# Late expert groups of a fused attention and mixture-of-experts kernel, taken by TensorE in seven pairs

## The chip, the core and the metric

The kernel runs on one core of a Trainium2 chip. The metric is the time of one execution on the device, in microseconds (us); the time before is the median of 3 runs.

## The reference, cut to what matters

For 2048 tokens of width 256 the reference computes a layer norm, windowed attention, and a mixture of 64 experts, of which each token takes 4, beside two shared experts:

```python
xn = _layernorm(x)
x = x + _L0_attn_ref(xn, ...) + _L0_ffn_ref(xn, ...)
# in _L0_ffn_ref
g = silu(einsum('nd,edf->nef', flat, wg))          # E = 64 experts, F = 64
u = einsum('nd,edf->nef', flat, wu)
routed = einsum('ne,nef,efd->nd', comb, g * u, wd) # comb: 4 of 64 per token
shared = einsum('nsh,shd->nd', silu(...) * ..., swd)
return routed + shared
```

## The kernel before, in words

The normed tokens are scattered by expert into rows of `xs_d`, so that each block of 128 rows belongs to one expert at most. There are 127 blocks (`NBLK`), in 32 groups of four (`GS`, `NGRP`). Which expert a block has is known only at run time: `wslice` holds three tables of integers in SBUF, and engines load entries of it into registers, four at a time, one load for a group.

A group G goes through these steps:

- **GpSimd** (POOL) `pick_weights(G)`, L1531 to 1547: for each block one copy of the expert's gate and up weights (128x256) out of `wall` into one of four places `wcur` (L1544); the copy for block i waits until TensorE has done block i-4. Behind the group's last copy stands `find_expert(G+1)`, the register load of L1525. `pick_down(G)`, L1549 to 1565: four copies of 128x128 down weights (L1563), which wait until an earlier group's down products have freed the place, then `find_down(G+1)`, the load of L1528. From group `OTHER_DOWN` (17) on, every second group has its down weights in other places (`dcur_late`).
- **TensorE** (PE) `ups(G)`: four matmuls for each of the four blocks (L665), on the 128x128 array, each with a wait for the weights (L663); then `find(G+1)`, the register load of L652; then `down(G-1)`: sixteen matmuls on halves of 64 rows (L690).
- **ScalarE** (ACT) `silu(G)` (L913) and **VectorE** (DVE) `hidden(G)` (L1301) between up and down; ACT `copy_y(G)`, two copies of the down products out of PSUM (L925) into one of two places `yb`.
- **SyncE** (SP) `store_y(G)` (L1796): one transfer of 512 KB from `yb` to `y_d` in HBM. On the same queue, between the stores, stand the loads of the shared experts' weights (L1803, L1805) and of `base_d` (L1812).

Each engine's order is written out by hand. TensorE's loop (L785) is: `ups(G)`, `find(G+1)`, then for the groups up to 14 two to four transposes of token blocks (`turn`, L639), then `down(G-1)`. GpSimd's loop (L1623) is `pick_weights(G)`, `pick_down(G-1)`. ACT's (L1017) is `silu(G)`, `copy_y(G-1)`. After the last group GpSimd fetches the results of each token by indirect transfers out of `y_d` (L1634), TensorE works on the shared experts (L604, L624), and VectorE sums up (L1341).

A register load, and an operation on registers (`snap`, L663), run on the engine's instruction sequencer, in order with the instructions that it hands on to the engine: what stands behind a load is not handed on before the load has ended.

Of the kernel before, what the change touches and what calls it, by code (L numbers as in the profile page):

```python
# [17 lines left out]
B, L, D = 4, 512, 256  # L18
# [5 lines left out]
E, F, TOPK = 64, 64, 4  # L24
S, HS = 2, 256
P = 128
NT = B * L // P
# [4 lines left out]
GS = 4  # L32
NGRP = -(-NBLK // GS)
# [13 lines left out]
WE = 2 * NC * F  # L47
# [6 lines left out]
def layout_constants():  # L54
# [51 lines left out]
SEMAPHORES = (  # L106

    "x0 x1 x2 x3 edges picks c32 router wproj c16 bias scattered wsh wshd wo v1_0 v1_1 v1_2 v1_3 placed0 placed1 bo base_stored "
    "w0 w1 w2 w3 w4 w5 w6 w7 wdn0 wdn1 wdn2 wdn3 wdn4 wdn5 wdn6 wdn7 acc0 acc1 acc2 acc3 xrow0 xrow1 xrow2 xrow3 xrow4 xrow5 xrow6 xrow7 y0 y1 out "

    "x_T kvr proj q_T k_T by_query max_T by_key weighted o_T a_T shared projected g_T up down "
    "totals ranked expert_row attended "
# [32 lines left out]
def build(nc, x, Wq, Wk, Wv, Wo, bo, router_w, router_bias, wg, wu, wd, swg, swu, swd, c32, c16, edges, w32, w16, out):  # L145
# [4 lines left out]
    s = {n: ctx.enter_context(nc.semaphore("s_" + n)) for n in SEMAPHORES}  # L150

    def sb(name, shape, dt=f32):
        return ctx.enter_context(nc.sbuf_tensor(name, shape, dt))
# [17 lines left out]
    wslice = sb("wslice", [1, 3, P], i32)  # L171
# [83 lines left out]
    NX, NW = 8, 4  # L255
    rg = Region(spare)
    wcur = [rg.take(WE) for _ in range(NW)]
    used_up = Region(small)
    xrow = [rg.take(D) for _ in range(NX // 2)] + [used_up.take(D) for _ in range(NX // 2)]


    dcur = [used_up.take(P), rg.take(P)] + [cb[:, 2 * i * P:2 * (i + 1) * P].bitcast(f32) for i in range(2)]
    OTHER_DOWN = NT * TOPK // GS + 1
    dcur_late = [x[:, h * P:(h + 1) * P] for x in xrow[0:2] for h in range(2)]
    down_weights_of = lambda G: dcur_late if G >= OTHER_DOWN and (G - OTHER_DOWN) % 2 == 0 else dcur

    sg = rg.take(GS * P)
    hT = [rg.take(GS * P) for _ in range(2)]
    yb = [rg.take(GS * D).rearrange("p (j d) -> p j d", d=D) for _ in range(2)]

    picks = kN[0:MROWS * NQG, near_of(NT - TPB)]
    PICKS_AT = NT - 2
# [2 lines left out]
    XB = NT * TOPK  # L275
# [74 lines left out]
    y_banks = lambda G: ((bank[3], bank[5]), (bank[6], bank[7]))[G % 2]  # L350
# [10 lines left out]
    def tensor(pe):  # L361
# [285 lines left out]
        block_reg = [[ctx.enter_context(pe.register(f"block{n}_{i}")) for i in range(GS)] for n in range(2)]  # L647

        def find(G):
            if G == 0:  # L650
                pe.wait_ge(s["wslice"], 1)
            pe.load(block_reg[G % 2], wslice[0:1, 2, G * GS:(G + 1) * GS])  # L652

        def up(i):
            G, j = divmod(i, GS)
            if i == GS:
                pe.wait_ge(s["exp"], XT(NT - 1))

            if i < XB:
                sem, n = turned(i)  # L660
                pe.wait_ge(sem, n)
            pe.wait_ge(s["weights"], i + 1)
            o = pe.snap(block_reg[G % 2][j], min_val=0, max_val=(XB - 1) * D)  # L663
            for c in range(NC):
                ins = pe.matmul(up_bank_of(G)[:, j * P:(j + 1) * P], wcur[i % NW][:, c * 2 * F:(c + 1) * 2 * F],  # L665
                                x_half[c][:, bass.ds(o, P)], start=c == 0, stop=c == NC - 1)
            ins.then_inc(s["up"], 1)

        def ups(G):
            for i in in_group(G):  # L670
                up(i)
# [111 lines left out]
        turns(8, FIRST)  # L783

        for G in range(1, NGRP + 1):  # L785
            if G == NGRP - 1:

                hidden(0, 0)
                down(G - 1)
            if G < NGRP:  # L790
                ups(G)
            if G < NGRP - 1:
                find(G + 1)
            if G == 1:
                project_out(NT - 1)
            for b in turns_of(G)[0]:
                turn(b)
            if G == NGRP:
                hidden(0, 1)
            if G != NGRP - 1:  # L800
                down(G - 1)
            for b in turns_of(G)[1]:
                turn(b)
# [5 lines left out]
    def scalar(act):  # L809
# [105 lines left out]
        def copy_y(G):  # L915
            n = len(in_group(G))
            act.wait_ge(s["down"], 2 * (G + 1))
            if G == 1:

                act.wait_ge(s["base_stored"], NT * 16)  # L920
            if G >= 2:
                act.wait_ge(s[f"y{G % 2}"], G // 2 * 16)

            for half, o in enumerate(y_banks(G)[0:2 if G < NGRP - 2 else 1]):
                act.activation(yb[G % 2][:, 0:n, half * P:(half + 1) * P], o[:, 0:n * P].rearrange("p (j d) -> p j d", d=P),  # L925
                               ACT.Copy).then_inc(s["y_out"], 1)

        act.wait_ge(s["v_fill"], 3)
# [86 lines left out]
        turn(9)  # L1015

        for G in range(1, NGRP + 1):  # L1017
            if G == NGRP - 1:
                copy_y(G - 1)
            if G < NGRP:  # L1020
                silu(G)
            for b in turns_of(G)[0][1:]:
                turn(b)
            if G != NGRP - 1:
                copy_y(G - 1)
            for b in turns_of(G)[1][1:]:
                turn(b)
            if G == NGRP - 1:
                act.activation(unread[:, :], ident[:, 0:1], ACT.Tanh)
# [4 lines left out]
    def vector(dve):  # L1034
# [269 lines left out]
        def copy_last_y(G):  # L1304
            n = len(in_group(G))
            dve.wait_ge(s["down"], 2 * (G + 1))
            dve.wait_ge(s[f"y{G % 2}"], G // 2 * 16)
            dve.tensor_copy(yb[G % 2][:, 0:n, P:2 * P], y_banks(G)[1][:, 0:n * P].rearrange("p (j d) -> p j d", d=P)).then_inc(s["y_out_dve"], 1)

        def shared_hidden(i):  # L1310
            g, k = divmod(i, FC)
# [139 lines left out]
    def gpsimd(pool):  # L1451
# [58 lines left out]
        def scatter():  # L1510
            pool.wait_ge(s["normed"], NT // 2)
            pool.wait_ge(s["normed_act"], NT // 2)
            for T in range(NT):
                b, t = divmod(T, TPB)
                pool.wait_ge(s["slots"], T // (NT // 2) + 1)
                for k in range(TOPK):
# [4 lines left out]
        expert_reg, down_reg = [[[ctx.enter_context(pool.register(f"{what}{n}_{i}")) for i in range(GS)] for n in range(2)]  # L1521
                                for what in ("expert", "down")]

        def find_expert(G):
            pool.load(expert_reg[G % 2], wslice[0:1, 0, G * GS:(G + 1) * GS])  # L1525

        def find_down(G):
            pool.load(down_reg[G % 2], wslice[0:1, 1, G * GS:(G + 1) * GS])  # L1528

        def pick_weights(G):  # L1530
            if G == 0:  # L1531
                pool.wait_ge(s["wslice"], 1)
                pool.wait_ge(s["scattered"], NT * TOPK * 16)
                find_expert(0)
                find_down(0)
            for i in in_group(G):

                if i < E and i % EG == 0:
                    pool.wait_ge(s[f"w{i // EG}"], LOADS["w"])
                if i >= NW:  # L1540
                    pool.wait_ge(s["up"], i - NW + 1)
                o = pool.snap(expert_reg[G % 2][i % GS], min_val=0, max_val=(E - 1) * WE)

                pool.tensor_copy(wcur[i % NW].rearrange("p (c g f) -> p c g f", c=NC, g=2),  # L1544
                                 wall[:, bass.ds(o, WE)].rearrange("p (g c f) -> p c g f", c=NC, g=2)).then_inc(s["weights"], 1)
            if G + 1 < NGRP:
                find_expert(G + 1)

        def pick_down(G):  # L1549
            if G == 0:  # L1550

                pool.wait_ge(s["max_T"], NT)
            elif G < OTHER_DOWN:
                pool.wait_ge(s["down"], 2 * G)
            elif G == OTHER_DOWN:
                pool.wait_ge(s["g_T"], XB)
            else:
                pool.wait_ge(s["down"], 2 * (G - 1))
            for i in in_group(G):
                if i < E and i % EG == 0:  # L1560
                    pool.wait_ge(s[f"wdn{i // EG}"], LOADS["wdn"])
                o = pool.snap(down_reg[G % 2][i % GS], min_val=0, max_val=(E - 1) * P)
                pool.tensor_copy(down_weights_of(G)[i % GS], wdn[:, bass.ds(o, P)]).then_inc(s["down_weights"], 1)  # L1563
            if G + 1 < NGRP:
                find_down(G + 1)

        pool.wait_ge(s["c32"], 16)
# [51 lines left out]
        for _ in slots:  # L1619
            pass  # L1620

        pick_weights(0)
        for G in range(1, NGRP + 1):  # L1623
            if G == 1:
                pick_down(0)
            if G < NGRP:
                pick_weights(G)
            if G > 1:
                pick_down(G - 1)
        pool.wait_ge(s["weights"], NBLK)  # L1630
        pool.wait_ge(s["rows"], 1)

# [4 lines left out]

        pool.wait_ge(s["y0"], NGRP // 2 * 16)  # L1640
        for T in range(FETCH_FIRST):
            fetch(T, TOPK - 1, y_d[0:(NGRP - 1) * GS * P])
        pool.wait_ge(s["y1"], NGRP // 2 * 16)
        for T in range(NT):

            if T:
# [5 lines left out]
    def sync(sp):  # L1652
# [136 lines left out]
        def store_y(G):  # L1789
            n = len(in_group(G))  # L1790
            if G < NGRP - 2:
                sp.wait_ge(s["y_out"], 2 * (G + 1))
            else:
                sp.wait_ge(s["y_out"], 2 * (NGRP - 2) + G - (NGRP - 2) + 1)
                sp.wait_ge(s["y_out_dve"], G - (NGRP - 2) + 1)
            sp.dma_start(y_d[G * GS * P:(G * GS + n) * P, :].rearrange("(j p) d -> p j d", p=P),  # L1796
                         yb[G % 2][:, 0:n, :]).then_inc(s[f"y{G % 2}"], 16)

        def load_late():
            sp.wait_ge(s["up"], LATE_AT)  # L1800
# [63 lines left out]
```

## Time and profile before

| | |
|---|---|
| time before, median of 3 runs | 389.16 us (388.09 to 390.13) |
| the profiled execution's own time | 388.2 us |
| its span, first to last instruction | 386.9 us |
| TensorE busy | 339.3 us (88%), mean granted clock 0.981 |
| VectorE, ScalarE, GpSimd busy | 249.8, 189.6, 261.1 us |

The span is a little shorter than the execution's time, which also holds what lies around the first and the last instruction. Busy shares are means over stages with different limits. The groups 15 to 29 lie between 229 and 275 us of the span; group G of these starts its up products at 229 us + 3.07 us x (G - 15).

### The profile page before, as it was taken

What the parts mean: (1) busy time and instruction counts of PE and PEld (TensorE: products, weight loads), DVE (VectorE), ACT (ScalarE), POOL (GpSimd) and SP (SyncE); (2) the same over time, 40 slices, a digit from 0 to 9 for tenths busy, and PEclk for the clock granted to TensorE, in tenths of its full rate; (3) what the DMA queues carried; (4) which work ended last, traced back from release to release, by engine and by line L of the source; (5) the groups of instructions that cost most, each with busy time, mean ns of one, the idle gap of its engine ahead of it and who ended that gap; (6) DMA issues with size and microseconds to landing.
All of it is one profiled execution on the core that took longest, in us unless ns stands there. A gap on an engine that the chain in (4) does not pass through costs nothing.

```text
span 386.9 us, 8679 instructions
## 1 busy us (share of the span) xinstructions
PE 339.3 (88%) x2711; PEld 251.5 (65%) x2711; DVE 249.8 (65%) x717; ACT 189.6 (49%) x359; POOL 261.1 (67%) x522
## 2 busy tenths in 40 slices
PE   6788497888898889899999999999999988989663
PEld 3776355566656455489999999999854554555352
DVE  4878897879889975555645544444443347394766
ACT  3684777787887864555555645545521010110100
POOL 5568988877687777325566667787737747577660
PEclk9999989999999999999999999999999999999969
DMA  8940234454665545789987845698853425244341
GB/s 256 221 129 3 82 125 153 142 175 154 176 186 168 190 148 163 206 224 300 298 271 251 265 157 182 194 299 270 278 182 105 122 68 148 85 136 127 90 136 41
DMA packets 73036, 66.81 MB, mean 173 GB/s; under 512 B 9053, under 2 KB 68701, under 8 KB 72993
## 3 DMA queue, kind: packets, MB, share of 16 engines
q1 hardware_dynamic: 66433, 49.30, 42.6%
q0 software_dynamic: 6144, 16.79, 13.8%
q8 instruction: 23, 0.38, 0.4%
q10 hardware_dynamic: 416, 0.18, 0.2%
q14 instruction: 20, 0.16, 0.1%
HBM read 36.78 MB, written 29.23 MB: 171 GB/s over the span
## 4 chain that ended last, share of the span: by engine, by line
PE 55%; DVE 18%; another core or an unknown queue 11%; issue 8%; ACT 6%; DMA 1%; DVEq 0%; ACTq 0%
PE bank L665 16%; PE bank L690 9%; PE bank L604 6%; PE bank L639 5%; PE bank L530 3%; DVE xall L1109 3%; PE bank L624 3%; PE bank L555 3%; DVE xall L1341 3%; PE bank L418 3%; PE bank L437 2%; PE bank L487 2%; DVE xall L1103 1%; PE bank L538 1%
## 5 line engine op out<-in xcount | busy, mean ns | idle before, releaser
L1634 POOL DMA_INDIRECT wall<-y_d,y_row x64 | 61.7, 964 | 34.0 <-issue 18.3
L1517 POOL DMA_INDIRECT xs_d<-spare,slot_i x64 | 64.4, 1007 | 22.2 <-issue 6.8
L1301 DVE TENSOR_TENSOR spare<-bank,spare 64x512 f32<-64x512 f32 (+1 forms) x64 | 44.1, 690 | 30.7 <-ACT spare L913 29.8
L665 PE MATMUL bank<-xall,spare 128*128 x508 | 63.8, 278 | 0.0
L1544 POOL COPY spare<-wall 128x256 f32 x127 | 48.6, 403 | 18.2 <-PE bank L665 9.1
L665 PEld LDWEIGHTS bank<-xall,spare 128*128 128x128 f32 x508 | 59.4, 192 | 2.1
L604 PE MATMUL bank<-xnT,xall 128*128 128x512 f32 x128 | 57.5, 594 | 0.4 <-issue 0.4
L925 ACT ACTIVATE spare<-bank 128x512 f32<-128x512 f32 (+1 forms) x62 | 33.7, 593 | 26.5 <-PE bank L690 18.1
L624 PE MATMUL bank<-xall 128*128 128x256 f32 x128 | 32.3, 403 | 11.6 <-DVE xall L1326 8.3
L864 ACT ACTIVATE xall<-bank 98x1024 bf16<-98x1024 bf16 x32 | 32.7, 1023 | 18.7 <-PE bank L437 15.9
L889 ACT ACTIVATE xall<-bank 128x512 f32<-128x512 f32 x16 | 9.2, 596 | 66.6 <-remote 41.4
L604 PEld LDWEIGHTS bank<-xnT,xall 128*128 128x128 f32 x128 | 24.0, 190 | 26.0 <-issue 25.2
L624 PEld LDWEIGHTS bank<-xall 128*128 128x128 f32 x128 | 25.5, 202 | 21.9 <-DVE xall L1326 10.1
L872 ACT ACTIVATE xall<-bank 128x512 f32<-128x512 f32 x64 | 36.3, 599 | 5.7 <-PE bank L487 3.5
L1341 DVE SCALAR_TENSOR_TENSOR xall<-wall,gate,xall 128x256 f32<-128x256 f32 x64 | 31.1, 487 | 2.3
L913 ACT ACTIVATE spare<-bank 64x512 f32<-64x512 f32 (+1 forms) x32 | 18.8, 588 | 27.1 <-PE bank L665 27.1
L855 ACT ACTIVATE xall<-xall 128x768 bf16<-128x768 f32 (+2 forms) x48 | 28.9, 625 | 2.4 <-DVE xall L1103 2.3
L1171 DVE COPY xall<-bank 128x256 f32<-128x256 f32 x32 | 13.6, 424 | 24.1 <-PE bank L639 23.7
L1109 DVE TENSOR_REDUCE xall<-bank 128x4 f32<-128x316 f32 x64 | 27.9, 476 | 0.3 <-PE bank L459 0.3
L1315 DVE SCALAR_TENSOR_TENSOR xall<-xall,bank 128x512 f32<-128x512 f32 x16 | 10.9, 681 | 25.7 <-ACT xall L889 21.9
L487 PE MATMUL bank<-xall,wdn 128*128 128x256 bf16 x120 | 21.0, 277 | 7.3 <-ACT xall L872 3.0
L1563 POOL COPY small<-wdn 128x128 f32 x24 | 7.1, 295 | 21.8 <-PE bank L690 21.7
(174 smaller groups left out, 638.7 us busy)
## 6 DMA issues: line engine op xcount, KB each, us to landing
y_d<-spare SPq DMA_DIRECT2D x31, 512.0 KB, 3.8
wall<-in_wg SPq DMA_DIRECT2D x16, 256.0 KB, 4.9
wall<-in_wu SPq DMA_DIRECT2D x16, 256.0 KB, 4.9
wdn<-in_wd SPq DMA_DIRECT2D x16, 256.0 KB, 4.2
spare<-xs_d SPq DMA_DIRECT2D x32, 128.0 KB, 3.0
small<-xs_d SPq DMA_DIRECT2D x32, 128.0 KB, 3.1
wall<-in_x SPq DMA_DIRECT2D x4, 512.0 KB, 5.4
base_d<-spare SPq DMA_DIRECT2D x16, 128.0 KB
```

What stands on the lines that cost most here:

```text
L604: ins = pe.matmul((gate_bank(i), up_bank(i))[half], wsh[:, c, half, ex, f0:f0 + P], xnT[:, c, g * GN:(g + 1) * GN], start=c == 0, stop=c = ...
L624: ins = pe.matmul(shared_bank(T), hs[T // GT % 2][:, k, t * P:(t + 1) * P], wshd[:, k, :], start=k == 0, stop=k == FC - 1)
L665: ins = pe.matmul(up_bank_of(G)[:, j * P:(j + 1) * P], wcur[i % NW][:, c * 2 * F:(c + 1) * 2 * F], x_half[c][:, bass.ds(o, P)], start=c == ...
L690: ins = pe.matmul(o[:, j * P:(j + 1) * P], hT[G % 2][rows64, j * P:(j + 1) * P], down_weights_of(G)[j][rows64, :], start=True, stop=True)
L872: act.activation(probs[n % 2][:, e * 512:(e + 1) * 512], bank[2 + e][:, :], ACT.Exp).then_inc(s["exp"], 1)
L925: act.activation(yb[G % 2][:, 0:n, half * P:(half + 1) * P], o[:, 0:n * P].rearrange("p (j d) -> p j d", d=P), ACT.Copy).then_inc(s["y_out ...
L1109: dve.tensor_reduce(maxf[T % 2][:, w * 8 + 4 * e:w * 8 + 4 * e + 4], bank[e][:, 0:4 * NEAR].rearrange("p (g n) -> p g n", g=4), AX.X, ALU.max,
L1301: ins = dve.tensor_tensor(hT[G % 2][half, 0:n], up_bank_of(G)[F:P, 0:n], sg[0:F, 0:n], ALU.mult)
L1341: dve.scalar_tensor_tensor(a, yk[:, T, k, :], gate[:, T, k:k + 1], a, ALU.mult, ALU.add).then_inc(s["sum"], 1)
L1517: pool.indirect_dma_start(out=xs_d, out_offset=bass.IndirectOffsetOnAxis(ap=slot_i[:, T, k:k + 1], axis=0), in_=x_n[b][:, t, :], in_offset ...
L1544: pool.tensor_copy(wcur[i % NW].rearrange("p (c g f) -> p c g f", c=NC, g=2), wall[:, bass.ds(o, WE)].rearrange("p (g c f) -> p c g f", c= ...
L1634: pool.indirect_dma_start(out=yk[:, T, k, :], out_offset=None, in_=of, in_offset=bass.IndirectOffsetOnAxis(ap=y_row[:, T, k:k + 1], axis=0 ...
```

## The change

The groups 16 to 29 are taken in seven pairs. On TensorE a pair is `ups(G)`, `ups(G+1)`, one register load of eight entries for the next pair (`find_pair`), `down(G-1)`, `down(G)`; between the two `ups` stands a wait for `hidden(G-1)`, since `ups(G+1)` writes the PSUM bank that it reads. ACT takes `silu` twice, then `copy_y` twice. On GpSimd a pair is the up weights of two groups (G+1 and G+2), then two register loads of eight entries each (`find_downs`, `find_experts`), then the down weights of the same two groups. `yb` has a third place, in the SBUF of four of the token rows that are used up by then, and the late groups go around in three. The down weights take their second set of places from group 15 on (17 before). At the end, GpSimd waits for the three places' stores.

```diff
+    used_up_rows = used_up.take(NX // 2 * D)
-    OTHER_DOWN = NT * TOPK // GS + 1
+    OTHER_DOWN = NT * TOPK // GS - 1
+    PAIRS = range(OTHER_DOWN + 1, NGRP - 2, 2)
...
+    yb = [v.rearrange("p (j d) -> p j d", d=D) for v in [rg.take(GS * D) for _ in range(2)] + [used_up_rows]]
+    Y_PLACE = [G % 2 if G < PAIRS.start else (G - PAIRS.start + 2) % 3 for G in range(NGRP)]
+    stores_ahead = lambda G: sum(Y_PLACE[g] == Y_PLACE[G] for g in range(G)) * 16
+    stores_into = lambda n: Y_PLACE.count(n) * 16
...
+        def find_pair(G):
+            pe.load(block_reg[0] + block_reg[1], wslice[0:1, 2, G * GS:(G + 2) * GS])
...
         for G in range(1, NGRP + 1):          # TensorE
+            if G in PAIRS:
+                ups(G)
+                pe.wait_ge(s["h"], G)
+                ups(G + 1)
+                if G + 2 in PAIRS:
+                    find_pair(G + 2)
+                else:
+                    find(G + 2)
+                down(G - 1)
+                down(G)
+                continue
+            if G - 1 in PAIRS:
+                continue
...
+            if G + 1 in PAIRS:
+                find_pair(G + 1)
+            elif G < NGRP - 1:
                 find(G + 1)
...
-            if G >= 2:                         # ScalarE, copy_y
-                act.wait_ge(s[f"y{G % 2}"], G // 2 * 16)
+            if G == PAIRS.start:
+                act.wait_ge(s["g_T"], XB)
+            elif G >= 2:
+                act.wait_ge(s[f"y{Y_PLACE[G]}"], stores_ahead(G))
...
+            if G in PAIRS:                     # ScalarE
+                silu(G)
+                silu(G + 1)
+                copy_y(G - 1)
+                copy_y(G)
+                continue
...
+        def find_experts(G):                   # GpSimd
+            pool.load(expert_reg[0] + expert_reg[1], wslice[0:1, 0, G * GS:(G + 2) * GS])
+
+        def find_downs(G):
+            pool.load(down_reg[0] + down_reg[1], wslice[0:1, 1, G * GS:(G + 2) * GS])
...
-            if G < NGRP:
+            if G <= PAIRS.start:
                 pick_weights(G)
-            if G > 1:
-                pick_down(G - 1)
+                if G > 1:
+                    pick_down(G - 1)
+            if G in PAIRS:
+                if G == PAIRS.start:
+                    pick_down(G)
+                pick_weights(G + 1)
+                pick_weights(G + 2)
+                find_downs(G + 1)
+                if G + 2 in PAIRS:
+                    find_experts(G + 3)
+                else:
+                    find_expert(G + 3)
+                pick_down(G + 1)
+                pick_down(G + 2)
+            if G == NGRP - 1:
+                pick_weights(G)
+                find_down(G)
+                pick_down(G)
...
-        pool.wait_ge(s["y0"], NGRP // 2 * 16)
+        last = Y_PLACE[NGRP - 1]
+        for n in range(3):
+            pool.wait_ge(s[f"y{n}"], stores_into(n) - (16 if n == last else 0))
         for T in range(FETCH_FIRST):
             fetch(T, TOPK - 1, y_d[0:(NGRP - 1) * GS * P])
-        pool.wait_ge(s["y1"], NGRP // 2 * 16)
+        pool.wait_ge(s[f"y{last}"], stores_into(last))
```

The comments that name an engine are added here; left out are the names of the new semaphore and register sets, and places where `G % 2` became `Y_PLACE[G]` or `set_of(G)`.

## Rows read from the trace of the kernel before

**Rows 1.** The chain that ended last, 221 to 236 us: start us, us, what.
```profile
221.64 1.79 PE bank L665 x16
223.43 0.48 PE bank L639 x4
...
229.04 1.98 PE bank L665 x16
231.02 1.09 PE bank L690 x16
232.11 1.98 PE bank L665 x16
```

**Rows 2.** Busy time by stretch: us, then each engine's busy time and count.
```profile
229.00:245.00 16.00, 16.00 (x168) 14.79 (x167) 7.17 (x11) 8.91 (x17) 12.36 (x42) 1.00 0.47 166
...
261.00:275.00 14.00, 14.00 (x151) 12.86 (x150) 5.85 (x9) 8.01 (x15) 11.47 (x38) 1.00 0.89 284
```

**Rows 3.** Who waited for whom, 229 to 275 us: total us, times, longest.
```profile
POOL small L1563 <- PE bank L690: 5.2, 6, 1.2
ACT spare L925 <- DMA y_d<-spare: 5.2, 4, 1.6
```

**Rows 4.** TensorE's instructions in order of time: start us, us, line, count.
```profile
262.77 2.05 PE L665 MATMUL bank<-xall,spare 128*128 x16
264.76 1.16 PE L690 MATMUL bank<-spare 64*128 64x128 f32 x16
...
267.83 0.49 PE L690 MATMUL bank<-small,spare 64*128 64x128 f32 x4
268.15 0.39 PE L690 MATMUL bank<-spare 64*128 64x128 f32 x4
268.38 0.61 PE L690 MATMUL bank<-cb,spare 64*128 64x128 f32 x8
```

**Rows 5.** GpSimd's copies in the same stretch.
```profile
262.40 1.00 POOL L1563 COPY spare<-wdn 128x128 f32 x4
263.65 1.74 POOL L1544 COPY spare<-wall 128x256 f32 x4 [0.25 <-PE bank L665]
266.61 0.30 POOL L1563 COPY small<-wdn 128x128 f32 x1 [1.22 <-PE bank L690]
```

**Rows 6.** TensorE's sequencer, one wait and one load: ns min/median/max, first and last start.
```profile
L663 PEldq FUSED_REGOPS  x1: 50/50/50, 265.6 to 265.6; - x1
...
L652 PEldq TENSOR_LOAD <-wslice x1: 1134/1134/1134, 265.9 to 265.9; - x1
```

**Rows 7.** TensorE's register loads, 186 to 230 us, then 245 to 272 us.
```profile
L652 PEldq TENSOR_LOAD <-wslice x11: 328/330/339, 189.7 to 229.4; - x11
...
L652 PEldq TENSOR_LOAD <-wslice x8: 617/836/1379, 247.4 to 269.3; - x8
```

**Rows 8.** The share of the DMA engines' time, last column but one.
```profile
230.20:231.10 0.90, 0.90 (x10) 0.78 (x10) 0.00 (x0) 0.04 (x1) 0.90 (x4) 1.00 0.00 0
231.10:232.60 1.50, 1.50 (x21) 1.38 (x22) 0.91 (x2) 0.96 (x2) 0.81 (x4) 1.00 0.95 337
```

**Rows 9.** ACT's copies of results, VectorE's step, and a store's issue on SyncE.
```profile
262.92 1.09 ACT L925 ACTIVATE spare<-bank 128x512 f32<-128x512 f32 x2 [0.49 <-PE bank L690]
...
265.49 1.40 DVE L1301 TENSOR_TENSOR spare<-bank,spare 64x512 f32<-64x512 f32 x2 [1.63 <-ACT spare L913]
...
L1796 SPq DMA_DIRECT2D y_d<-spare x1: 359/359/359, 230.2 to 230.2; - x1
```

**Rows 10.** GpSimd's register loads: L1525, 231 to 252 us, then L1528, 229 to 275.
```profile
L1525 POOLq TENSOR_LOAD <-wslice x7: 912/930/952, 231.2 to 249.6; - x7
...
L1528 POOLq TENSOR_LOAD <-wslice x15: 315/317/1372, 229.6 to 272.0; - x15
```

**Rows 11.** The end of the groups: the chain, and GpSimd's first fetch.
```profile
285.43 13.94 PE bank L604 x32
...
285.78 1.00 POOL L1634 DMA_INDIRECT wall<-y_d,y_row  x1 [6.32 <-DMA y_d<-spare]
```

More of the change, by code:

```diff
@@ L108 @@
     "x0 x1 x2 x3 edges picks c32 router wproj c16 bias scattered wsh wshd wo v1_0 v1_1 v1_2 v1_3 placed0 placed1 bo base_stored "
-    "w0 w1 w2 w3 w4 w5 w6 w7 wdn0 wdn1 wdn2 wdn3 wdn4 wdn5 wdn6 wdn7 acc0 acc1 acc2 acc3 xrow0 xrow1 xrow2 xrow3 xrow4 xrow5 xrow6 xrow7 y0 y1 out "
+    "w0 w1 w2 w3 w4 w5 w6 w7 wdn0 wdn1 wdn2 wdn3 wdn4 wdn5 wdn6 wdn7 acc0 acc1 acc2 acc3 xrow0 xrow1 xrow2 xrow3 xrow4 xrow5 xrow6 xrow7 y0 y1 y2 out "
     "x_T kvr proj q_T k_T by_query max_T by_key weighted o_T a_T shared projected g_T up down "
@@ L258, in build @@
     used_up = Region(small)
-    xrow = [rg.take(D) for _ in range(NX // 2)] + [used_up.take(D) for _ in range(NX // 2)]
+    used_up_rows = used_up.take(NX // 2 * D)
+    xrow = [rg.take(D) for _ in range(NX // 2)] + [used_up_rows[:, i * D:(i + 1) * D] for i in range(NX // 2)]
     dcur = [used_up.take(P), rg.take(P)] + [cb[:, 2 * i * P:2 * (i + 1) * P].bitcast(f32) for i in range(2)]
-    OTHER_DOWN = NT * TOPK // GS + 1
+    OTHER_DOWN = NT * TOPK // GS - 1
+    PAIRS = range(OTHER_DOWN + 1, NGRP - 2, 2)
     dcur_late = [x[:, h * P:(h + 1) * P] for x in xrow[0:2] for h in range(2)]
@@ L268, in build @@
     hT = [rg.take(GS * P) for _ in range(2)]
-    yb = [rg.take(GS * D).rearrange("p (j d) -> p j d", d=D) for _ in range(2)]
+    yb = [v.rearrange("p (j d) -> p j d", d=D) for v in [rg.take(GS * D) for _ in range(2)] + [used_up_rows]]
+    Y_PLACE = [G % 2 if G < PAIRS.start else (G - PAIRS.start + 2) % 3 for G in range(NGRP)]
+    stores_ahead = lambda G: sum(Y_PLACE[g] == Y_PLACE[G] for g in range(G)) * 16
+    stores_into = lambda n: Y_PLACE.count(n) * 16
     picks = kN[0:MROWS * NQG, near_of(NT - TPB)]
@@ L791, in tensor @@
                 ups(G)
-            if G < NGRP - 1:
+            if G + 1 in PAIRS:
+                find_pair(G + 1)
+            elif G < NGRP - 1:
                 find(G + 1)
@@ L920, in copy_y @@
                 act.wait_ge(s["base_stored"], NT * 16)
-            if G >= 2:
-                act.wait_ge(s[f"y{G % 2}"], G // 2 * 16)
+            if G == PAIRS.start:
+                act.wait_ge(s["g_T"], XB)
+            elif G >= 2:
+                act.wait_ge(s[f"y{Y_PLACE[G]}"], stores_ahead(G))
             for half, o in enumerate(y_banks(G)[0:2 if G < NGRP - 2 else 1]):
-                act.activation(yb[G % 2][:, 0:n, half * P:(half + 1) * P], o[:, 0:n * P].rearrange("p (j d) -> p j d", d=P),
+                act.activation(yb[Y_PLACE[G]][:, 0:n, half * P:(half + 1) * P], o[:, 0:n * P].rearrange("p (j d) -> p j d", d=P),
                                ACT.Copy).then_inc(s["y_out"], 1)
@@ L1017, in scalar @@
         for G in range(1, NGRP + 1):
+            if G in PAIRS:
[4 more added lines that the diff above has]
+                continue
+            if G - 1 in PAIRS:
+                continue
             if G == NGRP - 1:
@@ L1306, in copy_last_y @@
             dve.wait_ge(s["down"], 2 * (G + 1))
-            dve.wait_ge(s[f"y{G % 2}"], G // 2 * 16)
-            dve.tensor_copy(yb[G % 2][:, 0:n, P:2 * P], y_banks(G)[1][:, 0:n * P].rearrange("p (j d) -> p j d", d=P)).then_inc(s["y_out_dve"], 1)
+            dve.wait_ge(s[f"y{Y_PLACE[G]}"], stores_ahead(G))
+            dve.tensor_copy(yb[Y_PLACE[G]][:, 0:n, P:2 * P], y_banks(G)[1][:, 0:n * P].rearrange("p (j d) -> p j d", d=P)).then_inc(s["y_out_dve"], 1)
         def shared_hidden(i):
@@ L1522, in gpsimd @@
                                 for what in ("expert", "down")]
+        set_of = lambda G: (G + (G > PAIRS.start)) % 2
         def find_expert(G):
-            pool.load(expert_reg[G % 2], wslice[0:1, 0, G * GS:(G + 1) * GS])
+            pool.load(expert_reg[set_of(G)], wslice[0:1, 0, G * GS:(G + 1) * GS])
         def find_down(G):
-            pool.load(down_reg[G % 2], wslice[0:1, 1, G * GS:(G + 1) * GS])
+            pool.load(down_reg[set_of(G)], wslice[0:1, 1, G * GS:(G + 1) * GS])
+        def find_experts(G):
+            pool.load(expert_reg[0] + expert_reg[1], wslice[0:1, 0, G * GS:(G + 2) * GS])
+        def find_downs(G):
+            pool.load(down_reg[0] + down_reg[1], wslice[0:1, 1, G * GS:(G + 2) * GS])
         def pick_weights(G):
@@ L1541, in pick_weights @@
                     pool.wait_ge(s["up"], i - NW + 1)
-                o = pool.snap(expert_reg[G % 2][i % GS], min_val=0, max_val=(E - 1) * WE)
+                o = pool.snap(expert_reg[set_of(G)][i % GS], min_val=0, max_val=(E - 1) * WE)
                 pool.tensor_copy(wcur[i % NW].rearrange("p (c g f) -> p c g f", c=NC, g=2),
                                  wall[:, bass.ds(o, WE)].rearrange("p (g c f) -> p c g f", c=NC, g=2)).then_inc(s["weights"], 1)
-            if G + 1 < NGRP:
+            if G < PAIRS.start:
                 find_expert(G + 1)
+            elif G == PAIRS.start:
+                find_experts(G + 1)
         def pick_down(G):
@@ L1561, in pick_down @@
                     pool.wait_ge(s[f"wdn{i // EG}"], LOADS["wdn"])
-                o = pool.snap(down_reg[G % 2][i % GS], min_val=0, max_val=(E - 1) * P)
+                o = pool.snap(down_reg[set_of(G)][i % GS], min_val=0, max_val=(E - 1) * P)
                 pool.tensor_copy(down_weights_of(G)[i % GS], wdn[:, bass.ds(o, P)]).then_inc(s["down_weights"], 1)
-            if G + 1 < NGRP:
+            if G < PAIRS.start:
                 find_down(G + 1)
@@ L1796, in store_y @@
             sp.dma_start(y_d[G * GS * P:(G * GS + n) * P, :].rearrange("(j p) d -> p j d", p=P),
-                         yb[G % 2][:, 0:n, :]).then_inc(s[f"y{G % 2}"], 16)
+                         yb[Y_PLACE[G]][:, 0:n, :]).then_inc(s[f"y{Y_PLACE[G]}"], 16)
         def load_late():
```

## The prediction

> **What bounds the kernel now.** I read the chain that ended last first, then the busy time by stretch, the waits, and each engine in order of time. In the stretch that the change touches the chain stays on TensorE without a break [rows 1], TensorE is busy all of it, at the full clock (granted 1.00, the 2.4 GHz level) [rows 2], and no row of the waits has TensorE as the one that waits [rows 3]. What ACT and GpSimd wait for there, 5.2 us each in the largest rows shown, is off the chain. So the stage ends when TensorE has got through its stream, and a late group costs 3.07 us, from 229.04 to 232.11.
>
> That stream is not dense. Up products that are followed by a transpose on the same 128x128 array take 1.79 us (0.112 us a matmul); followed by down products, on 64 rows, they take 1.98 [rows 1]. The change of shape costs 0.19. The down products run at 0.23 us for four once they are under way (268.15 to 268.38) [rows 4], so sixteen need 0.92, and the chain gives them 1.09: 0.17 for the change back. Check: 1.79 + 0.92 + 0.36 = 3.07.
>
> **The change, part by part.** I count time from T, the start of a pair's first up product.
>
> *Fewer changes of shape.* A pair is 2 x (1.79 + 0.92) + 0.36 = 5.78 us against 2 x 3.07 = 6.14. Seven pairs save 7 x 0.36 = 2.5 us, all of it on the chain, if everything that TensorE needs is there. Its down products are then due at T + 3.58 + 0.19 = T + 3.77.
>
> *TensorE's register load.* This is where I expect the gain to go. Today the load starts at 265.9 [rows 6], with the group's up products (265.85), and the down products behind it are due at 267.83 [rows 4]: 1.9 us of cover, and the longest load took 1.38 [rows 7]. The sequencer can run that far ahead because the weights of all four blocks are there. In a pair they are not: the second group's weights go into the four places that the first group's products free one by one. The rows show how long that takes: up products from 262.77 [rows 4], the next group's four copies until 263.65 + 1.74 = 265.39 [rows 5], that is T + 2.62. The sequencer stands at the fourth of these waits until then, and goes from such a wait (265.6) to the load (265.9) in 0.3 us [rows 6]. So the load cannot start before T + 2.9, and 0.87 us of cover is left.
>
> What does a load of eight take? No row has one. A load of four took 0.33 us at the least [rows 7], and 0.84 in the median of the stretch with traffic, 1.38 at most. Below, eight cost no more than four on idle DMA engines, 0.33; above, two of the slowest, 2 x 1.38 = 2.76. I take two of the median, 1.67, because eight entries are the work of two of today's loads and because the load meets traffic. GpSimd's rows fit: 0.93 in loads that fall together with a store, 0.32 in those that don't [rows 10]. Where the store lies: it is issued at 230.22 as ACT's copies end, DMA share is 0.00 for the 0.9 us behind that and 0.95 in the next 1.5 [rows 8, 9]. In pairs the preceding down products end at T - 0.8 and T + 0.1, ACT's copies take 1.09 each [rows 9] and end at T + 0.3 and T + 1.4, and the two stores run from T + 1.2 to T + 2.8 and, queued behind, to T + 4.4. A load from T + 2.9 is in the second. It ends at T + 4.57, 0.80 after the down products were due. What TensorE takes from there to its first matmul no row shows exposed; I count nothing.
>
> A pair then costs 0.80 - 0.36 = 0.44 us more than two groups now. In the first pair only one store is near; I count it at nothing. Sum: 6 x 0.44 = +2.6.
>
> *GpSimd.* Its two loads of eight stand behind the pair's last up copy, which needs the place of the pair's eighth block: today the fourth copy starts at about T + 2.2 (four in 1.74 us, the last over at T + 2.62), the eighth follows 1.79 later, at T + 4.0. Lower bound for both: 2 x 0.32; upper 4 x 0.93 = 3.7 [rows 10]. Half of the first in traffic gives 0.93 + 3 x 0.32 = 1.9, so T + 5.9. The down copies behind them wait for the first down products anyway: T + 4.57 + 0.92, and some 0.4 for the start and the last matmul's end [rows 4], T + 5.9. So I count nothing here, but there is no margin: eight down copies (today 1.00 for four [rows 5]) follow, then the up copy for the next pair's fifth block, which TensorE wants 1.9 us into that pair. Adding these up (5.9 + 2.0 + 0.4 + 0.3 = 8.6 against the next T, 6.6, + 1.9 = 8.5), lateness of these loads goes through to TensorE one for one. That GpSimd's loads delay its copies today is in the row with 1.22 us idle [rows 5]: it is put down to TensorE's down products, which had ended 3.6 us before.
>
> *The rest.* The wait for `hidden(G-1)`: VectorE ends 2.06 us after the up products (266.89 against 264.83) [rows 4, 9], the down products take 2.0 of that, and the second up products come 1.8 later: covered. Results: with three places ACT need not wait for a store that has just begun; its 5.2 us of such waits [rows 3] go, but TensorE did not wait for ACT. SyncE's loads behind the stores (shared weights, `base_d`) move with them; they have tens of us. Other down places from group 15 on: the copies wait for the last transposes, which stand in group 14, ahead of this stretch. The end: fetches start when the stores have landed (285.78) and the shared experts with TensorE (285.43) [rows 11]; both move with the stage, so I pass its time on whole.
>
> The profiled execution took 388.2 us; 388.2 + 2.6 = 390.8. The median of the runs is 389.16, 0.96 above it, and the forecast for a median is **391.8**.
>
> **The rivals.**
>
> *B, the load is covered.* If eight entries cost what four do, TensorE's load is over by T + 2.9 + 0.84, in time, and the pairs save up to 2.5 us: 386.7. GpSimd's two then take 0.64 to 1.25 and end at T + 4.6 to T + 5.25 against a wait that ends at T + 5.0 or so, which takes back up to 0.25 us a pair: 388.4 at the other end. For it: four entries at 0.33 may be mostly one round trip. Against: loads that are partly in traffic lie in between (0.617, the least of eight [rows 7]), as if entries were read one after the other. The Trainium skill, "DMA: Bandwidth & Descriptors", section "Latency and other measured facts", gives a floor of about 600 ns for such a load, which unrolling by four spreads; that would make eight nearly as cheap as four. The trace differs on the floor, 0.33 [rows 7].
>
> *C, GpSimd becomes the bound.* If each entry is paid for and both loads meet traffic (shared weights and `base_d` fill the gaps: DMA share 0.89 in the last third [rows 2]), they take 2.8, midway between 1.9 and 3.7, end at T + 6.8, and the next pair's fifth block is 0.9 late on top of the forecast: (0.44 + 0.9) x 6 = 8 us, 397.2. It decides from T + 5.9 on. The Trainium skill, "Runtime: NRT & Kernel Launch", section "Instruction fetch mechanics", gives about 200 ns per register even in bulk. By that rule a load of eight is an estimated 1.6 us, GpSimd's two end at T + 7.2, and the time would be 399.6. The trace does not agree where DMA engines are idle (0.33 for four); in traffic it does.
>
> *D, the two cancel.* If only the first four of TensorE's entries meet the store (0.84 + 0.33), the load ends at T + 4.1, 0.3 late, and the pair gains nothing worth measuring: 389.2. The same time results if the change does not do what it says, as when the changes of shape cost nothing once the stream is gated by weights.
>
> **How the numbers follow.** Chances: forecast 0.42, B 0.26, C 0.14, D 0.18. 0.5% is 1.95 us, about what a measurement of this kernel can tell from no change; faster means below 387.2, slower above 391.1. Faster: most of B, 0.22. Same: the rest of B, D, and the lower end of the forecast, 0.30. Slower: 0.48. The forecast's own range, with loads from 1.4 to 2.1 us, is 390.2 to 394.4. The range for 8 in 10 reaches from B's better end to C, less C's upper half: **386.3 to 397.0**.
>
> **What would show it.** TensorE's loads drop from 32 to 25. Right if the seven long ones take about 1.7 us and each is followed by a gap of about 0.8 before the down products, with a pair at about 6.6 us and down copies not waiting for loads. B shows as pairs at 5.8 with no gap. C shows as a gap ahead of the pair's fifth block (line L663 waiting on GpSimd's copies) and periods over 7. Changes of shape that cost less than 0.36 us together, or stores that lie elsewhere than at T + 1.2 to 4.4, would make the sum wrong from the start.

## The result and the profile after

The changed kernel is slower: 395.93 us in the median of 10 runs against 390.41 of the kernel before beside it, a ratio of 1.0137 with a 95% interval of 1.0092 to 1.0181, so +5.3 us (3.6 to 7.1) on 390 us. The ratios here leave out runs that took over 1.5% longer than the fastest of the same kernel.

The profiled execution took 397.53 us, 9.3 more than the one of before, but not all of that is the change. Runs of one kernel spread by 6 to 8 us here, and in this execution the part ahead of the pairs, which the change hardly touches, took 4.6 us longer: the first up product of group 16 starts at 236.65 us of the span, not at 232.04. So I measure the stage itself, from the first up product of group 16 to the first of group 30, the seven pairs: 43.03 us before (232.04 to 275.07), 47.68 after (236.65 to 284.33). What follows takes the same in both (111.8 and 111.9 us). The stage's +4.65 us lies within the interval.

The head of the profile's page, with the up products as one group of TensorE:

```profile
span 396.2 us, 8666 instructions
PE 342.1 (86%) x2711; PEld 253.9 (64%) x2711; DVE 250.6 (63%) x717; ACT 189.2 (48%) x359; POOL 259.8 (66%) x522
L674 PE MATMUL bank<-xall,spare 128*128 x508 | 63.5, 278 | 4.0 <-POOL spare L1586 3.8
```

The up products (L665 before, L674 now) take as long as before but now wait 4.0 us, and a row that TensorE did not have before [rows 3] names GpSimd's copies of up weights (L1586). TensorE in order of time, from pair 20 to pair 24 (a pair is named by its first group; start us, us, line, count):

```profile
253.82 0.61 PE L674 MATMUL bank<-xall,spare 128*128 x4
255.26 1.16 PE L699 MATMUL bank<-spare 64*128 64x128 f32 x16 [0.83 <-DVE spare L1335]
...
257.24 3.94 PE L674 MATMUL bank<-xall,spare 128*128 x32
261.35 1.16 PE L699 MATMUL bank<-spare 64*128 64x128 f32 x16 [0.17 <-DVE spare L1335]
...
263.34 2.05 PE L674 MATMUL bank<-xall,spare 128*128 x16
266.31 2.05 PE L674 MATMUL bank<-xall,spare 128*128 x16 [0.92 <-POOL spare L1586]
268.29 1.16 PE L699 MATMUL bank<-spare 64*128 64x128 f32 x16
```

There are two kinds of gap. Ahead of the down products at 255.26 TensorE is idle; the row puts it down to VectorE's L1335, which had ended at 254.61. It is TensorE's own register load, from 253.51 for 1.58 us, so to 255.09; the down products start 0.17 us behind it, as they do in every pair with such a gap. And in the middle of pair 24, between 265.39 and 266.31, the second group's up products wait for weights.

The register loads of eight entries (TensorE's L661, GpSimd's L1570 and L1567; ns min/median/max):

```profile
L661 PEldq TENSOR_LOAD <-wslice x7: 588/592/1579, 234.0 to 273.5; - x7
...
L1570 POOLq TENSOR_LOAD <-wslice x7: 562/696/2132, 242.2 to 282.3; - x7
...
L1567 POOLq TENSOR_LOAD <-wslice x7: 560/566/1459, 235.8 to 276.8; - x7
```

GpSimd's copies around the wait of pair 24:

```profile
263.77 1.00 POOL L1607 COPY spare<-wdn 128x128 f32 x4 [2.02 <-PE bank L699]
...
265.66 2.38 POOL L1586 COPY spare<-wall 128x256 f32 x6
```

Here too the 2.02 us are not TensorE's down products, which had freed the place at about 262.6, but the two loads: 261.33 to 263.00 and 263.03 to 263.59. The down copies start late, and so does the first up copy behind them, at 265.66. Pair by pair, from the starts of the matmuls (a dense step is 0.11 us, a change of shape 0.20; both are taken off the gaps):

```
pair            16    18    20    22    24    26    28    sum
us            7.27  6.56  6.75  6.09  6.94  6.08  7.97  47.66   (before: 6.15 each)
gap inside    1.42  0.23  0.01  0     1.09  0.23  1.81   4.79   (waits for GpSimd's up weights)
gap to down   0     0.49  0.90  0.25  0     0     0.32   1.96   (waits for TensorE's own load)
```

### The profile page after: what moved, and what is told of

It is laid out like the page before. It is cut to its first block, busy times and chain, and to the rows that moved or that the text cites. A ratio compares the mean times of both kernels' runs of the same rounds, so it can differ in the third digit from the quotient of the medians.

```text
span 396.2 us, 8666 instructions
## 1 busy us (share of the span) xinstructions
PE 342.1 (86%) x2711; PEld 253.9 (64%) x2711; DVE 250.6 (63%) x717; ACT 189.2 (48%) x359; POOL 259.8 (66%) x522
## 4 chain that ended last, share of the span: by engine, by line
PE 50%; DVE 20%; another core or an unknown queue 11%; issue 9%; ACT 5%; DMA 2%; POOL 1%; POOLq 0%; DVEq 0%; SPq 0%; ACTq 0%
PE bank L674 13%; PE bank L699 8%; PE bank L645 5%; PE bank L610 4%; DVE xall L1375 4%; DVE xall L1143 3%; PE bank L536 3%; PE bank L561 3%; PE bank L630 2%; PE bank L424 2%; PE bank L443 2%; DMA wall<-in_x 2%; DVE xall L1349 2%; PE bank L544 1%
## 5 line engine op out<-in xcount | busy, mean ns | idle before, releaser
L674 PE MATMUL bank<-xall,spare 128*128 x508 | 63.5, 278 | 4.0 <-POOL spare L1586 3.8
L1335 DVE TENSOR_TENSOR spare<-bank,spare 64x512 f32<-64x512 f32 (+1 forms) x64 | 44.1, 690 | 35.2 <-ACT spare L937 20.3
L674 PEld LDWEIGHTS bank<-xall,spare 128*128 128x128 f32 x508 | 59.4, 192 | 6.2 <-issue 4.9
L1586 POOL COPY spare<-wall 128x256 f32 x127 | 48.7, 400 | 18.7 <-PE bank L674 7.5
L951 ACT ACTIVATE spare<-bank 128x512 f32<-128x512 f32 x51 | 27.5, 597 | 18.0 <-PE bank L699 15.2
L1607 POOL COPY spare<-wdn 128x128 f32 x58 | 15.5, 293 | 12.4 <-PE bank L699 8.7
```

The costliest lines, as they stand in the source:

```text
L1335: ins = dve.tensor_tensor(hT[G % 2][half, 0:n], up_bank_of(G)[F:P, 0:n], sg[0:F, 0:n], ALU.mult)
```

## The experiments

The times of these runs spread by several us, and what follows the stage took 112 to 118 us in them, so the stage from the profile decides, and ratios stand beside it where there are several runs. Each stage is read from one execution: where nothing waits it repeats (43.03 us in two kernels), but two executions of the changed kernel gave 47.68 and 48.23 us, so half a us between two of these says little.

**GpSimd without register loads in the pairs.** The late groups use older registers and so other experts' weights; that part of the computation is changed.

```diff
-                find_downs(G + 1)
-                if G + 2 in PAIRS:
-                    find_experts(G + 3)
-                else:
-                    find_expert(G + 3)
                 pick_down(G + 1)
```

> The changed kernel without GpSimd's register loads inside the pairs: its registers keep older entries, so the late groups multiply with other experts' weights than the routing asks for; everything else is as in the changed kernel. I measure the stage from the first up product of group 16 to that of group 30, 43.03 us before and 47.68 after. Theory 1 (GpSimd's two loads make the next pair's up weights late; gaps inside the pairs add up to 4.8 us): the stage falls to 43 to 44 us, the gaps inside the pairs go, and the whole is 4 us faster than the changed kernel. Theory 2 (TensorE's own load of eight is what costs, as the forecast had it): the stage stays at 47 to 48 us.

Measured: 46.61 us; ratio to the kernel before 1.0097 (1.0043 to 1.0151). The gaps inside the pairs go (0.00 to 0.03), except in the first pair, whose load stands ahead of the pairs. But TensorE's own load now costs more: it took 1.42 us in the median, up to 2.45, and the gaps ahead of the down products grow to 4.2 us in all.

```profile
L661 PEldq TENSOR_LOAD <-wslice x7: 587/1419/2451, 232.4 to 271.1; - x7
```

Theory 1 alone had expected 43 to 44 us, theory 2 47 to 48; neither holds by itself.

**TensorE without register loads in the pairs** (the late groups take other token blocks).

```diff
                 ups(G + 1)
-                if G + 2 in PAIRS:
-                    find_pair(G + 2)
-                else:
-                    find(G + 2)
                 down(G - 1)
```

> The changed kernel without TensorE's register loads inside the pairs: the late groups take other token blocks than theirs; everything else is as in the changed kernel. Theory 1 (GpSimd): the gaps ahead of the down products go (1.9 us in all), but down products that end sooner don't bring GpSimd's copies sooner, so part comes back as gaps inside the pairs: stage 46 to 47.5 us. Theory 2 (TensorE's load): the stage falls by the forecast's 0.8 us a pair and more, to 42 to 43 us.

Measured: 45.87 us; ratio 1.0109 (1.0032 to 1.0187); no gaps ahead of down products, gaps of 0.23 to 0.25 inside four pairs and 1.41, 1.10 and 1.48 in pairs 16, 24 and 28. That is near theory 1 and far from 42 to 43.

**Neither.** Both edits (other experts and token blocks).

> Neither engine loads registers inside the pairs (other experts and other token blocks in the late groups). Both theories: nothing is left but the stream of TensorE, 7 x 5.78 = 40.5 us for the stage, 2.5 us less than before. If it stays above 41.5, a third cost is in the pairs (the wait for the hidden layer, the places of results, copies), or the saving of 0.36 us a pair is not there.

Measured: 42.57 us; ratio to the kernel before 0.9953 (0.9907 to 0.9999). Six pairs take 5.88 us; the first still takes 7.27, with 1.42 of it the wait for weights. That misses the 40.5 us expected, and the bound of 41.5: the first pair's load stands ahead of the pairs and was left in, and a pair without gaps takes 0.1 us more than 5.78 (below). But six pairs at 5.88 us, against 6.15 before, show that the saving is there. Against this run TensorE's loads alone cost 46.61 - 42.57 = 4.04, GpSimd's alone 3.30, both together 5.11: each hides part of the other. While TensorE waits for its load, GpSimd's copies catch up: in the changed kernel pairs 20 and 22, behind gaps of 0.49 and 0.90 us, have none inside, and without TensorE's loads the same pairs have 0.23 to 0.25.

```profile
243.34 3.97 PE L674 MATMUL bank<-xall,spare 128*128 x32
247.24 1.16 PE L699 MATMUL bank<-spare 64*128 64x128 f32 x16
...
249.22 3.97 PE L674 MATMUL bank<-xall,spare 128*128 x32
```

**The places alone**: `PAIRS` empty, groups one by one, with the third place for results and the early second set of down places.

> No pairs: the groups one by one as before, with the third place for results and the second set of down places from group 15. Both theories: the stage is 43.0 us as before and the time the same within 0.5%; ACT's waits for stores (5.2 us before) go. A rival, that the third place itself costs or gives something, would show as a stage that is off by more than 0.3 us.

Measured: 43.03 us, ratio 0.999 (0.9939 to 1.0041). ACT's wait for stores [rows 3] is gone from its waits, and the stage is what it was: this part is worth nothing by itself.

**TensorE's load earlier**, with twice the registers:

```diff
                 ups(G)
+                if G + 2 in PAIRS:
+                    find_pair(G + 2)
+                else:
+                    find(G + 2)
                 pe.wait_ge(s["h"], G)
                 ups(G + 1)
-                if G + 2 in PAIRS:
...
                 down(G - 1)
```

> The changed kernel with twice as many registers on TensorE, so that its load of eight for the next pair stands between the pair's two sets of up products, 1.9 us ahead of the next weights it has to wait for. Nothing is left out. Both theories: the gaps ahead of the down products go. If what the runs without loads showed holds (without TensorE's loads 45.87 us, as GpSimd's loads alone still delay the up weights), the stage is 45.5 to 46.5 us. If TensorE's load were the only cost, it would be 40.5 to 41.5.

Measured: 45.85 us, the same as without TensorE's loads (45.87): from there the load is hidden whole.

**GpSimd's load of experts split** into two of four, behind the down copies (the first pair's load, which is split likewise, is left out here):

```diff
                 find_downs(G + 1)
-                if G + 2 in PAIRS:
-                    find_experts(G + 3)
-                else:
-                    find_expert(G + 3)
                 pick_down(G + 1)
+                find_expert(G + 3)
                 pick_down(G + 2)
+                if G + 2 in PAIRS:
+                    find_expert(G + 4)
```

> The changed kernel with GpSimd's load of experts split in two loads of four, each behind four down copies (where the copies still queued hide it), and only the load of down entries left between the last up weights and the down weights; the first pair likewise. TensorE's load stays. If GpSimd's loads in that one place make the up weights late, the gaps inside the pairs go except where the one load left meets a store, the first pair falls from 7.27 to 6.3 us or less, and TensorE's load is what remains: stage 45 to 46.6 us. If GpSimd's copies as such are too slow for pairs, the gaps stay at 0.3 and more and the stage at 47.

Measured: 48.41 us. The clean pairs' gaps go (0.00 to 0.04) and the first pair falls to 6.68, but pair 28 takes 9.50, and the stage misses the 45 to 46.6 expected, as the first pair misses its 6.3. Two things are in pair 28: a wait of 2.07 us for up weights, behind the one load left in that place (2.15 us), and TensorE's clock, which fell to 0.50 behind that wait; its next 16 up products took 3.59 us, not 2.05. Without the 1.6 us of the lower clock the stage would be an estimated 46.8.

**Both moved.**

> Both moves together, nothing left out. If the two register loads are the whole cost of the pairs, the stage is 41.0 to 42.3 us (5.9 to 6.0 a pair, more where GpSimd's load left in its place meets a store), 0.7 to 2 us under the kernel before; the time is then 0.2 to 0.5% below before, at the edge of what the timing can tell. If it is above 43, moving the loads costs what leaving them out did not.

Measured: 47.35 us; ratio 1.0007 (0.9973 to 1.0041). Four pairs take 5.89 us, but pair 24 takes 7.50 and pair 28 9.62. Ahead of these two, GpSimd's load of down entries had taken 1.79 and 2.25 us, with stores and SyncE's other loads in flight; pair 28 also holds about 1.6 us of a lower clock (last section):

```profile
L1571 POOLq TENSOR_LOAD <-wslice x7: 563/567/2253, 243.3 to 283.2; - x7
```

So the stage misses the 41.0 to 42.3 expected, by the clause that the expectation had left open, the load that meets transfers. But this execution took 402.33 us, more than all but one of the twelve runs (median 396.25), and the ratio says level with the kernel before, so what the stage is in a usual run of this version isn't shown.

**A third load on GpSimd.**

```diff
                 find_downs(G + 1)
+                pool.load(third_reg, wslice[0:1, 1, G * GS:(G + 2) * GS])
```

> The changed kernel with one more load of eight entries on GpSimd, between the two, into registers that nothing reads. If lateness of GpSimd's loads goes through to TensorE one for one, each of six pairs is 0.5 to 0.9 us longer and the stage 50.5 to 53 us. If TensorE's own load covers it (the forecast's view that GpSimd's loads end in time), the stage stays within 1 us of 47.68.

Inconclusive: the trace has no row of the added load, whose registers nothing reads. The run is a second one of the changed kernel: 48.23 us against 47.68. It divides the loss otherwise: the gaps inside the pairs come to 3.4 us, not 4.8, and those ahead of the down products to 3.9, not 2.0. In pair 26 TensorE's load took 1.88 us, where it took 0.59 before, and pair 28 then has 0.35 us inside instead of 1.81.

```profile
L661 PEldq TENSOR_LOAD <-wslice x7: 587/840/1884, 234.9 to 274.6; - x7
```

**Other transfers moved**, in the changed kernel:

```diff
-            for i in range(GS * G, GS * (G + 1)):
-                if i > LATE_AT + 2 and i % 2:
-                    next(late, None)
-                if i > ACC_AT + 2 and i % 4 == 0:
-                    next(base, None)
+            if G % 2 and G - 1 > PAIRS.start and G + 3 < NGRP - 1:
+                sp.wait_ge(s["up"], GS * (G + 3))
+                next(late, None)
         for _ in late:
             pass
+        for _ in base:
+            pass
```

> The changed kernel with other DMA traffic in the pairs: the shared experts' weights one transfer a pair, issued when the pair's up products are done, and the four transfers of base_d behind the last store. Nothing is left out. If the longest register loads (1.67 and 2.13 us on GpSimd) come from these transfers on top of the stores, they fall to 0.6 to 0.9 us, pairs 24 and 28 to about 6.5, and the stage to 45 us; TensorE's loads, which meet the stores, stay at 1.2 to 1.6 us with gaps of 0.5 to 0.9. If the stores alone make the long loads, the stage stays at 47 to 48 us.

Measured: 46.10 us, 1.1 above the 45 expected; the first pair still takes 7.31. GpSimd's loads in the pairs are now 0.57 us but for one (0.85). In all six traces that have its load of down entries and these transfers, the longest took 1.81 to 2.25 us; in this one and the next, with them moved, 0.85 and 0.74. So the longest went with those transfers on top of the stores. TensorE's load meets the stores in pairs 18 to 26 and takes 1.20 to 1.45 us there; these pairs take 6.51 to 6.58 us, with gaps of 0.47 to 0.72 ahead of the down products:

```profile
L661 PEldq TENSOR_LOAD <-wslice x7: 588/1386/1449, 230.7 to 269.8; - x7
...
L1570 POOLq TENSOR_LOAD <-wslice x7: 565/567/847, 238.9 to 277.5; - x7
```

**All moved**: both loads, these transfers, and in the first pair the up weights of group 17 ahead of the down weights of group 16. Nothing is left out.

> Both register loads moved as in the run with both moved, the first pair's up weights ahead of its down weights, and the DMA transfers moved as in the run before this one. Nothing is left out. If register loads in traffic are all that is left in the way, every pair takes 5.9 to 6.0 us and the stage 41.2 to 42.0 us, 1.0 to 1.8 us (0.3 to 0.5%) under the kernel before, if the work after the groups does not get longer by the later transfers. If the stage is above 42.5, something else than these loads holds the pairs.

Measured: 41.38 us, 1.65 less than before; 111.9 us behind it, as before; ratio 0.996 (0.9922 to 0.9998) to the kernel before. The first pair takes 5.75 us, the dense stream, four take 5.88, two 6.04 and 6.07. This version is faster than both kernels, by the stage clearly, by the timing just so.

```profile
241.30 3.96 PE L675 MATMUL bank<-xall,spare 128*128 x32
245.20 1.16 PE L700 MATMUL bank<-spare 64*128 64x128 f32 x16
...
247.18 3.97 PE L675 MATMUL bank<-xall,spare 128*128 x32
251.08 1.16 PE L700 MATMUL bank<-spare 64*128 64x128 f32 x16
```

## Why the prediction was right in sign and too low in size

The forecast was +2.6 us, the measured change +5.3 (+4.65 in the stage). The sign and the range held; the likeliest size did not, and two of its steps failed. That the total came as near as it did is in part luck: in the profiled execution TensorE's gaps are 1.96 us where the forecast had 4.8, and GpSimd's 4.79 where it had nothing.

*Fewer changes of shape, 0.36 us a pair: shown.* A pair with nothing late takes 5.75 us (first pair of the run with all moved) against 6.15. With a fifth block that is late by only 0.03 to 0.04, it takes 5.88, because the first matmul after a break takes 0.21 us to the next one, not 0.11.

*TensorE's load: the mechanism was right, its price too high for this kernel.* Where the up weights are in time it starts 3.0 to 3.2 us into the pair (2.9 forecast). Priced at 1.67 us, it took 0.59 in three pairs and 0.85 to 1.58 in the other three, and its gaps come to 1.96 us, not 4.8 (3.9 in the second execution). From its end to the first down product, counted at nothing, it takes 0.17 us. The wait for up weights moves the load to a later time, but that explains only some of the short ones. In the first pair it came when the DMA engines were idle; in pair 24 it took 0.59 us with them busy (the share is the last column but one), and in pair 26 0.59 with no long wait ahead of it:

```profile
241.00:241.60 0.60, 0.60 (x8) 0.60 (x7) 0.00 (x0) 0.00 (x0) 0.55 (x2) 1.00 0.00 0
267.40:268.10 0.70, 0.70 (x9) 0.70 (x7) 0.05 (x1) 0.00 (x0) 0.61 (x3) 1.00 1.07 379
```

Why those two were short isn't shown. Where GpSimd is not held up by transfers (the run with other transfers moved), the load takes 1.20 to 1.45 us in five pairs, which take 6.51 to 6.58 us, against 6.58 in the forecast. That agreement is partly luck too: the cheaper load makes up for the 0.17 us and for the 0.1 us behind a break.

*GpSimd's loads, "I count nothing here, but there is no margin": this step failed.* The second half was right: what comes late there goes through. Two loads of 1.13 us together cost 0.23 us in the next pair, where TensorE was not late itself; of 2.23 and 2.71 us, they cost 1.09 and 1.81. The first half was wrong: the gaps inside the pairs are 4.79 us, more than all of TensorE's (3.4 against 3.9 in the second execution). The forecast had priced the pair of loads at 1.9 us for every pair, too much for most (1.13) and too little for the two that decide, and it let them end behind a long load of TensorE that often was short. Rival C, with a chance of 0.14, was this mechanism, though by one long load in two pairs and not by two long ones in six.

*"In the first pair ... I count it at nothing": this failed too.* It costs 1.12 us more than two groups before. Its load of experts (L1567, 1.46 us beside a store, DMA share 0.95) and the down copies of two groups stand ahead of group 17's up copies, as the chain shows:

```profile
235.79 0.44 POOLq L1567
...
239.31 0.41 POOL spare L1586
239.72 0.25 issue
239.96 2.05 PE bank L674 x16
```

Splitting that load brought the pair to 6.68, and also changing the order to 5.75.

*The rest, counted at nothing: held.* The places alone changed nothing, no wait for the hidden layer is left once TensorE's load is out of the way (no gap ahead of the down products in the run with that load earlier), and the work behind the groups kept its length.

*Price of eight entries.* Between the bounds of 0.33 and 2.76 I took twice the load of four. Without transfers, eight cost 0.56 to 0.59 us where four cost 0.32 to 0.33. The Trainium skill, "Runtime: NRT & Kernel Launch", section "Instruction fetch mechanics", gives about 200 ns per register. The trace differs: in quiet each of the further four entries cost 0.06 us, and only loads in transfers come near (1.58 us for eight on TensorE, up to 2.25 on GpSimd).

## What to carry to other kernels

Making two groups into one takes the sequencer's lead away: a register load that four ready blocks used to hide stood bare once the weights ahead of it came one by one, and loads that had cost no time on two engines now cost some on each. Place such a load where the engine still has queued work, and away from the transfers' reads and writes, before counting what the fewer switches save. And price a thing that has no margin by its longest case, not by its mean: here the first pair and two others carried 4.3 of the 6.75 us of gaps.

## What the runs showed of the hardware

A register load can take four times as long and more when the DMA engines are at work: four entries 0.32 us in quiet and up to 1.75 (in the second execution of the changed kernel), eight 0.56 and up to 2.45 (in the run without GpSimd's loads). It need not: see the 0.59 us at a share of 1.07 above. Which of reads and writes does it was not separated.

After a long wait TensorE's clock can fall. In the run with both loads moved TensorE was idle from 278.1 to 280.1 us, and while it worked again the granted clock fell from 1.00 to 0.50 (1.2 GHz); the next 16 up products took 2.88 us, not 2.05. Columns: stretch, length, busy time and count by engine, granted clock, DMA share, GB/s.

```profile
276.10:278.10 2.00, 2.00 (x18) 1.85 (x16) 0.70 (x2) 1.31 (x3) 1.34 (x6) 1.00 1.09 386
278.10:280.10 2.00, 0.05 (x1) 0.00 (x0) 1.28 (x2) 0.59 (x1) 1.20 (x5) 1.00 1.08 369
...
281.50:283.00 1.50, 1.50 (x10) 1.27 (x8) 0.00 (x0) 0.00 (x0) 0.80 (x2) 0.50 1.08 382
...
284.70:286.70 2.00, 2.00 (x28) 1.88 (x25) 1.39 (x2) 1.74 (x4) 1.61 (x7) 1.00 0.01 5
```

Of the 9.62 us of pair 28 there, about 1.6 are the lower clock (0.83 on the up products, 0.75 on the down products) and 2.18 the wait ahead of it. The run with the load of experts split shows the same fall behind a wait of 2.07 us; in the changed kernel a wait of 1.81 us was not followed by one.
